# Weight, token and activation groups in a new order, with a root chain per token pair, in a gated attention and feed-forward kernel

## What was changed

- The groups' order becomes W0 0, W0 1, x 0, W0 2, W0 3, x 1, W0 4 to 6, W1, D: the x groups are the third and the sixth.
- After the attention sum, mean, variance and the eleven-step inverse root are taken for tiles 0 and 1, then again for tiles 2 and 3, in place of once for four; `normalise` waits for its pair alone.
- Jobs are ordered by token pair for the first eight chunks, then by column for all four tiles. Two lie in the slot of group 3, two in that of group 5, and two in each of the slots 6 to 11; before, 16 jobs lay in slots 7 to 15.
- `turn(0)`, `large(0)` and `move(0)` go behind the attention product, as does `amax(1)`. ctx is loaded ahead of all W0 groups but the first two.
- VectorE shares the subtraction in groups 4 and 7 (before 6 and 8), and in the 8-chunk groups behind the last W0 group as before.

```diff
--- before.py
+++ after.py
@@ -42,7 +42,7 @@
     xg = [("x", k, 0, 2 * HC) for k in range(TT // 2)]
     w1 = [("w1", h, c, n) for h in range(HC) for c, n in parts]
     dg = [("d", i, c, n) for i in range(TT) for c, n in parts]
-    groups = w0[:6] + xg + w0[6:] + w1 + dg
+    groups = w0[:2] + xg[:1] + w0[2:4] + xg[1:] + w0[4:] + w1 + dg
     units = []
     for kind, k, c0, n in groups:
         if kind in ("w0", "x"):
@@ -74,19 +74,17 @@
 
 
     COLS = [(c, min(UNIT, IC - c)) for c in range(0, IC, UNIT)]
-    JOBS = [(i, c, w) for c, w in COLS[:2] for i in (0, 1)]
-    JOBS += [(i, c, w) for c, w in COLS[2:] for i in (0, 1)]
-    JOBS += [(i, c, w) for c, w in COLS for i in (2, 3)]
+    JOBS = [(i, c, w) for t in range(0, TT, 2) for c, w in COLS[:2] for i in (t, t + 1)]
+    JOBS += [(i, c, w) for c, w in COLS[2:] for i in range(TT)]
     unit_at = {u[0:2] if u[0] in ("w0", "x") else u: first_unit[g] + j for g in range(G) for j, u in enumerate(units[g])}
-    slots = list(range(XG[0] + 1, XG[0] + 10))
-    jobs_at = {g: [n for n in range(len(JOBS)) if n * len(slots) // len(JOBS) == g - slots[0]] for g in slots}
-
-
-    ON_DVE = [XG[0], XG[1] + 1] + [g for g in range(XG[1] + 2, G) if groups[g][3] == QW]
+    jobs_at = {XG[0] + 1: [0, 1], XG[1]: [2, 3]}
+    jobs_at.update({XG[1] + 1 + n: [4 + 2 * n, 5 + 2 * n] for n in range(len(JOBS) // 2 - 2)})
+    W0_AT = [g for g in range(G) if groups[g][0] == "w0"]
+
+
+    ON_DVE = W0_AT[3::2] + [g for g in range(W0_AT[-1] + 1, G) if groups[g][3] == QW]
     SLICES = [1 if g in ON_DVE else 2 for g in range(G)]
 
-    X1_AT = {1: [0, 1], 2: [2, 3]}
-    NORM_AT = 3
     SECOND_AT = {D0 + 2 * i + 4: i for i in range(TT) if D0 + 2 * i + 4 <= G}
     MORE_BANKS = first_unit[D0 + 2]
     MOVE_FIRST = G - 2
@@ -259,14 +257,12 @@
                 sp.dma_start(xs[:, b * TB:(b + 1) * TB, :], x_d[:, b * TB:(b + 1) * TB, :]).then_inc(x_in[b], 16)
             for n, v in enumerate((s1, z1, s2, z2, g_xattn, g_ffn)):
                 sp.dma_start(prow[:, n:n + 1], v.rearrange("(a n) -> a n", a=1)).then_inc(par_in, 16)
-            sp.dma_start(w0s[:, 2:4, :], w0_d[:, 2:4, :]).then_inc(w0_in[1], 16)
             for n in range(2 * B):
                 b, part = ctx_half(n)
                 sp.dma_start(cs[:, b, part], ctx_d[:, b, part]).then_inc(ctx_sem[n], 16)
-                if n:
-                    k = n + 1
-                    sp.dma_start(w0s[:, 2 * k:2 * k + 2, :], w0_d[:, 2 * k:2 * k + 2, :]).then_inc(w0_in[k], 16)
-            for n in range(2 * B + 1, IC // 2):
+                if n == 1:
+                    sp.dma_start(w0s[:, 2:4, :], w0_d[:, 2:4, :]).then_inc(w0_in[1], 16)
+            for n in range(2, IC // 2):
                 sp.dma_start(w0s[:, 2 * n:2 * n + 2, :], w0_d[:, 2 * n:2 * n + 2, :]).then_inc(w0_in[n], 16)
             sp.dma_start(b0s[:, :], bias0.rearrange("(a n) -> a n", a=1)).then_inc(bias_in, 16)
             sp.dma_start(b1s[:, :], bias1.rearrange("(a n) -> a n", a=1)).then_inc(bias_in, 16)
@@ -449,9 +445,7 @@
             invert(0)
             dve.wait_ge(x_in[1], 16)
             spread(2)
-            divide(0)
             last = spread(3)
-            amax(1)
             dve.wait_ge(dve_step, last)
             for i in range(TT):
                 root_at[0] = gather(i)
@@ -463,7 +457,6 @@
             at_rs = mark(dve.reciprocal(rs[:, 0:1], S1))
             for n in range(3):
                 root_step(slice(0, TT), n)
-            floor_amax(1)
             dve.reciprocal(rs[:, 1:2], S2)
             dve.tensor_scalar(ss12, S1, S2, None, ALU.mult).then_inc(par_ready, 1)
             for n in range(3, 6):
@@ -474,7 +467,6 @@
             dve.tensor_copy(corner[:, 0:1], row)
             for n in range(6, 9):
                 root_step(slice(0, TT), n)
-            invert(1)
             dve.tensor_scalar(corner[:, 1:2], row, nf[:, 0:1], None, ALU.mult)
             for n in range(9, ROOT_STEPS):
                 root_step(slice(0, TT), n)
@@ -497,17 +489,54 @@
                 lift_x(b * TB)
                 lift_x(b * TB + 1)
                 if b == 0:
-                    divide(1)
+                    divide(0)
+            amax(1)
+            dve.wait_ge(tanh_ready, 1)
+            at_gain = mark(dve.tensor_scalar(att_gain[:, :], ss12, th[:, 0:1], None, ALU.mult))
+            floor_amax(1)
+
+
+            dve.wait_ge(dve_step, at_gain)
+            add_attention(0)
+            add_attention(1)
+            invert(1)
+            dve.wait_ge(x1_ready, 2)
+            spread(0)
+            last = spread(1)
+            dve.wait_ge(dve_step, last)
+            gather(0)
+            root_at[0] = gather(1)
+            for n in range(ROOT_STEPS):
+                root_step(slice(0, 2), n)
+            minus_mean(slice(0, 2))
+            divide(1)
             amax(2)
+            add_attention(2)
+            add_attention(3)
             floor_amax(2)
-
-            for g in range(G):
-                tiles = X1_AT.get(g, ())
+            dve.wait_ge(x1_ready, TT)
+            spread(2)
+            invert(2)
+            last = spread(3)
+            divide(2)
+            dve.wait_ge(dve_step, last)
+            gather(2)
+            root_at[0] = gather(3)
+            amax(3)
+            for n in range(ROOT_STEPS):
+                root_step(slice(2, TT), n)
+            minus_mean(slice(2, TT))
+            floor_amax(3)
+            amax(4)
+            invert(3)
+            floor_amax(4)
+
+            for g in range(2, G):
                 if g + 3 < G and g + 3 not in XG:
                     amax(g + 3)
                 if g + 2 < G:
                     invert(g + 2)
-                if 1 < g + 1 < G:
+                if g + 1 < G:
                     divide(g + 1)
                 if g + 3 in XG:
                     amax(g + 3)
@@ -515,23 +544,6 @@
                     floor_amax(g + 3)
                 if g in ON_DVE:
                     subtract(g)
-                if tiles:
-                    if tiles[0] == 0:
-                        dve.wait_ge(tanh_ready, 1)
-                        at_gain = mark(dve.tensor_scalar(att_gain[:, :], ss12, th[:, 0:1], None, ALU.mult))
-                        dve.wait_ge(dve_step, at_gain)
-                    for i in tiles:
-                        add_attention(i)
-                    for i in tiles:
-                        dve.wait_ge(x1_ready, i + 1)
-                        last = spread(i)
-                    if tiles[-1] == TT - 1:
-                        dve.wait_ge(dve_step, last)
-                        for i in range(TT):
-                            root_at[0] = gather(i)
-                        for n in range(ROOT_STEPS):
-                            root_step(slice(0, TT), n)
-                        minus_mean(slice(0, TT))
             for i in range(TT - 1):
                 finish(i, slice(0, H), i + 1)
             for h, cols in enumerate(HALVES):
@@ -569,7 +581,7 @@
 
             def normalise(i):
 
-                act.wait_ge(norm_ready, 1)
+                act.wait_ge(norm_ready, i // 2 + 1)
                 act.activation(xb[:, i, :], xs[:, i, :], ACT.Identity, scale=rstd[:, i:i + 1],
                                bias=nmr[:, i:i + 1]).then_inc(xb_ready, 1)
 
@@ -613,34 +625,37 @@
 
             act.wait_ge(const_ready, 1)
             act.activation(warm[:, :], ones[0:1, 0:2], ACT.Gelu)
-            large(0)
             act.wait_ge(par_ready, 1)
             act.activation(th[:, :], pc[:, 4:6], ACT.Tanh).then_inc(tanh_ready, 1)
             quant_ctx(0)
             quant_ctx(1)
             lift_ctx(0)
             lift_ctx(1)
-            move(0)
             move_q1(0)
             move_q1(1)
+            sum_rows(0)
             quant_ctx(2)
-            sum_rows(0)
             quant_ctx(3)
             lift_ctx(2)
             lift_ctx(3)
             move_q1(2)
             move_q1(3)
+            large(0)
+            sum_rows(1)
+            normalise(0)
+            normalise(1)
             large(1)
-            sum_rows(1)
-            for g in range(1, G + 1):
+            move(0)
+            large(2)
+            move(1)
+            normalise(2)
+            normalise(3)
+            for g in range(2, G + 1):
                 if g >= MOVE_FIRST:
                     move(g - 1)
-                if g == NORM_AT:
-                    for i in range(TT):
-                        normalise(i)
                 if g + 1 < G:
                     large(g + 1)
-                if 2 <= g < MOVE_FIRST:
+                if 3 <= g < MOVE_FIRST:
                     move(g - 1)
                 for n in jobs_at.get(g - 1, ()):
                     gelu(n)
@@ -711,6 +726,8 @@
                         pe.wait_ge(t_dve, ON_DVE.index(g) + 1)
                     pe.wait_ge(diag_ready, u + 1)
                     bank, before = bank_of(u)
+                    if u == 1:
+                        pe.wait_ge(arow_ready, B)
```

(5 more changed lines are left out.)

## What the kernel has to compute

```python
def fake_quant(v, s, z):                       # 0 to 255
    return (clip(round(v / s + z), 0, 255) - z) * s
def qdq(v):                                    # per row, per chunk of 128
    scale = maximum(amax(abs(v)), 1e-4) / 448
    return (v / scale).astype(float8_e4m3fn).astype(f32) * scale

x = x + tanh(g_xattn) * (fake_quant(layernorm(x)) @ fake_quant(ctx))   # ctx 2 x 512 x 512
X = layernorm(x).astype(bf16)
D = gelu(qdq(X) @ qdq(W0).T + bias0).astype(bf16)                      # 512 x 1792
E = (qdq(D) @ qdq(W1).T + bias1).astype(bf16)
x = x + tanh(g_ffn) * E
```

## Where the time went without the edit

| what | before |
|---|---|
| time, median of 3 | 112.23 us |
| profiled execution: its own time | 113.31 us |
| profiled execution: span in the trace | 110.7 us |
| VectorE busy | 84.9 us (77%) |
| TensorE matmul busy | 80.9 us (73%) |
| GpSimd busy | 75.8 us (68%) |
| ScalarE busy | 73.4 us (66%) |
| granted TensorE clock, mean of the span | 0.892 |
| DMA, 7.97 MB | mean 72 GB/s |

### Profiler output for the unedited kernel

The page is one execution under the profiler, slowest core; times in us unless marked ns, Lnnn a source line. Parts: engine busy times, 40 slices in busy tenths (PEclk is TensorE's granted clock), DMA queues, the critical chain, the costliest instruction groups (busy, mean ns, idle before and its releaser), DMA issues.

```text
span 110.7 us, 1772 instructions
## 1 busy us (share of the span) xinstructions
PE 80.9 (73%) x565; PEld 54.7 (49%) x566; DVE 84.9 (77%) x181; ACT 73.4 (66%) x119; POOL 75.8 (68%) x101
## 2 busy tenths in 40 slices
PE   0020739999840094769999999999973999999970
PEld 0010533534430083667566677675753777677740
DVE  0689999999988999999990496979769998504211
ACT  5003799998516986777264979967898689473420
POOL 4044800008998299999959469998799999999100
PEclk9999999999995555555569999999999999999999
DMA  2999999400000000000000000000000000012022
GB/s 55 381 360 309 383 377 403 190 9 0 0 6 0 0 0 0 0 0 0 0 9 3 0 0 0 0 0 6 3 0 0 0 0 6 27 67 87 7 95 95
DMA packets 4856, 7.97 MB, mean 72 GB/s; under 512 B 366, under 2 KB 2415, under 8 KB 4848
## 3 DMA queue, kind: packets, MB, share of 16 engines
q1 hardware_dynamic: 4848, 7.87, 19.9%
HBM read 6.82 MB, written 1.05 MB: 71 GB/s over the span
## 4 chain that ended last, share of the span: by engine, by line
PE 53%; DVE 24%; issue 9%; DMA 5%; ACT 5%; SPq 1%; DVEq 0%
PE fbank L738 10%; PE ebank L754 6%; DVE sbank L400 6%; PE abank L754 6%; PE abank L738 6%; PE tbank L721 6%; PE tbank L722 5%; DMA xs<-in_x 5%; DVE stats L339 3%; PE fbank L736 3%; DVE xs L348 2%; ACT big L581 2%; DVE zz L426 2%; DVE cs L426 2%; PE fbank L694 2%
## 5 line engine op out<-in xcount | busy, mean ns | idle before, releaser
L316 POOL TENSOR_TENSOR tt<-zz,big 128x512 f16<-128x512 f32 (+1 forms) x25 | 28.6, 1160 | 20.1 <-ACT big L581 20.0
L721 PE MATMUL tbank<-diag,tt 128*128 128x128 bf16 x166 | 26.5, 249 | 16.4 <-ACT w0t L599 9.1
L306 POOL TENSOR_SCALAR_AFFINE_SELECT diag<-amf 128x512 bf16<-128x512 f32 (+1 forms) x50 | 31.6, 656 | 3.8 <-DVE amf L409 3.8
L721 PEld LDWEIGHTS tbank<-diag,tt 128*128 128x128 f16 x166 | 18.3, 113 | 22.2 <-POOL tt L316 12.0
L722 PE MATMUL tbank<-diag,big 128*128 128x128 bf16 x166 | 26.6, 250 | 0.0
L581 ACT ACTIVATE big<-zz 128x1024 f16<-128x1024 f32 (+1 forms) x15 | 14.8, 984 | 9.5 <-DVE zz L426 9.5
L400 DVE TENSOR_REDUCE sbank<-w0s 128x8 f32<-128x1024 bf16 (+1 forms) x15 | 17.2, 1147 | 3.6 <-DMA w0s<-in_L_ffn_W 3.6
L722 PEld LDWEIGHTS tbank<-diag,big 128*128 128x128 f16 x166 | 18.9, 114 | 0.0
L316 POOL TENSOR_TENSOR tt<-cs,big 128x512 f16<-128x512 f32 (+1 forms) x15 | 16.2, 1093 | 2.5 <-ACT big L581 2.5
L581 ACT ACTIVATE big<-cs 128x1024 f16<-128x1024 f32 (+1 forms) x10 | 9.9, 993 | 3.1 <-DVE cs L426 3.1
L738 PE MATMUL fbank<-w0t,xt 128*128 128x512 f32 x32 | 11.4, 484 | 0.0
(11 more groups left out here) (96 smaller groups left out, 142.4 us busy)
## 6 DMA issues: line engine op xcount, KB each, us to landing
cs<-in_ctx SPq DMA_DIRECT2D x4, 512.0 KB, 7.9
w0s<-in_L_ffn_W SPq DMA_DIRECT2D x7, 256.0 KB, 8.7
w1s<-in_L_ffn_W SPq DMA_DIRECT2D x4, 448.0 KB, 9.2
xs<-in_x SPq DMA_DIRECT2D x2, 512.0 KB, 4.4
out<-xs SPq DMA_DIRECT2D x3, 256.0 KB, 2.0
out<-xs SPq DMA_DIRECT2D x2, 128.0 KB, 1.8
prow<-in_L_xattn_x_scale SPq DMA_DIRECT2D x2, 0.0 KB
prow<-in_L_xattn_x_zp SPq DMA_DIRECT2D x2, 0.0 KB
```

What stands on the lines that cost most here:

```text
L306: pool.affine_select(out=diag[:, u % DIAGS, 0:w, :], in_=src, compare_op=ALU.is_equal, fill=0.0, base=0, pattern=[[0, w], [-1, P]], channe ...
L316: pool.tensor_tensor(tt[:, g % BUFS, cols], ZZ[g % len(ZZ)][:, cols], big[:, g % BUFS, cols], ALU.subtract).then_inc(t_pool, 1)
L721: pe.matmul(dst, tt[:, q, cols], diag[:, u % DIAGS, c, :], start=True, stop=False)
```

## A guess before measuring

The limit was taken to alternate between VectorE's second normalisation, full TensorE and TensorE starved for D. 4 us earlier, less work put off and worse balance, gave 1 us later: 113.0 us, range 108.8 to 116.5.

## On the chip

Change in run time: +7.4%.

The time rises from 112.23 us to 120.63 us, the median of four runs (119.50 to 121.25). The ratio is 1.074, with a 95% interval of 1.064 to 1.084. The predicted 113.0 us, with a range up to 116.5, was too low. The ratios here leave out executions over 1.5% above the fastest of the same kernel; the traces of the kernel before, of the front alone and of the jobs put back late are of such executions, so a difference of 1 us between two traces is not secure.

A forecast was written before the change was run, and what follows sets the result against it.

The forecast's parts named there:

- an idle stretch before the jobs: TensorE before the first job: the idle stretch stays, so first jobs still run at the low clock, some 8 us earlier.
- the jobs would end near 76 us: TensorE's job slots: two jobs and a turn fill about 3.8 us each, and the jobs end near 76 us.
- 4 us earlier: Front: a divide (1.20 us) and an amax (1.21 us) leave VectorE's path; first pair's attention sum starts 4 us earlier.
- the groups left when the jobs end: Behind the jobs: seven groups (12 to 18) pass at GpSimd's pace, with little for TensorE.
- a change within 2%: Whole kernel time: chance 0.42 within 2%, against 0.26 faster and 0.32 slower by over 2%.
- seven groups between 76 and 88 us: After the jobs: groups 12 to 18 pass GpSimd before the first second-layer product, near 88 us against 86.7.
- 6 us put off: VectorE behind the attention product: three amaxes and two divides, about 6 us, now come there.
- 2 us of a second chain: VectorE's front: a second root chain adds about 2 us.
- the rest 1 us: Sum for the whole kernel: 4 us earlier, less work put off and worse balance, gives 1 us later.
- one low stretch: Clock: falls to a mean of 0.64 while TensorE idles from 31.5 to 38.6 us; first jobs still run low.
- these 20 us: Behind the first second-layer product: the 20 us are TensorE's and stay.
- The strongest way to the other side: Job slots: GpSimd and ScalarE keep up, D groups are ready, the starved 6.1 us mostly go; about 108.5 us.

The follow-up runs named there:

- the front alone: Against the kernel after: x groups back at six and seven, 16 jobs back in slots 7 to 15 in their old order; 118.9 us, 1.054 times before.
- the jobs put back late: Against the kernel after: only the jobs put back into slots 7 to 15, 16 over nine slots, in the new order of jobs; 123.28 us, no ratio given.

## Looking back

### Why the prediction was wrong

The main cause of the slowdown from 112.23 to 120.63 us is the new front. VectorE's maxima and divides of the groups behind the first were put behind the attention product, and a second root chain was set before them. So GpSimd started its fifth subtraction at 43.7 us and not at 38.1, and was idle for no longer behind the fourth than before (7.4 us for 7.6). With the front alone, and the x groups and jobs as in the kernel before, the time was already 1.054 times before (1.039 to 1.068), against 1.074 for the whole change, and the second layer began at 93.6 us, where it begins at 93.4 with the whole change and began at 86.7 before.

- **What the forecast had right.** It said that an idle stretch before the jobs stays, that the jobs would end near 76 us (they ended at 77.5), that the attention sum would start 4 us earlier (3.45), and that the groups left when the jobs end pass at GpSimd's pace with TensorE starved. All four are in the trace after. The direction of the change of time was right too, though the forecast held a change within 2% the likeliest. The first job came 5.1 us earlier (46.0 for 51.1), not 8.
- **The step that failed: seven groups between 76 and 88 us.** The forecast let the second layer begin near 88 us, 1.3 us later than before. It began at 93.4. Its own row gave GpSimd about 3 us a group, which is some 20 us for seven; it allowed 12, which at that pace is four groups, so GpSimd would have had to be three groups ahead when the jobs ended. It was one ahead: as they ended, GpSimd was starting the subtraction of the group with number 13 (counted from 0), at 76.9 us. From that one on, the six up to number 18 took 2.6 us each, and the last of them ended at 92.7 us.
- **What stood behind it: a balance that its own terms do not give.** The forecast set "4 us earlier" for attention against "6 us put off" and "2 us of a second chain" and called the rest 1 us; its own terms leave 4. Measured at the fifth divide, 10.6 us more of work and waiting lay behind the start of the attention sum, against 3.45 us won ahead of it: 7.2 us later. To the put-off work (about 6 us) and the chain (2.5) come one more maximum ahead of that divide (1.2 us) and a wait of 0.46 us, neither of which was in the forecast. The work that was put off had run while VectorE waited for the attention product, and with it gone the product came only 3.45 us sooner: 2.85 us of the wait were left, and idle. Moving just two maxima (1.2 us each) back into the wait brought the fourth subtraction 1.9 us and the second layer 1.8 us forward in the trace; the times of that kernel (1.069, 1.056 to 1.083) don't separate it from the change.
- **The second chain.** It was put at about 2 us. Put alone into the kernel before, it cost 3.0% (2.0 to 4.1%), about 3.3 us, of which the trace of one execution shows 1.4. The term was right or somewhat small. The other piece alone, the put-off work with one chain for all tiles and the new order of the loads, cost 4.3% (3.5 to 5.1%).
- **The clock.** The forecast had one low stretch. There are two: in the 16.4 us of short turns the granted clock falls to the lower level, 1.2 GHz, at about 82 us, and it stays there to 99 us. The second layer's first eight matmuls took 3.78 us for 2.11, and from its first product to 116.0 it took 22.6 us, where it had taken 20.5 us before: 2.1 us. The forecast let these 20 us stay as they were. With the front alone the low clock lasted only from 92.5 to 96 us and the second layer took 21.1 us, after the same late start. So this is a surcharge on the late start and not the main cause. The Trainium skill, page "TensorE: Matmul & The Clock Gate", section "HAM oscillation — how this bites in real kernels", tells of a kernel whose matmul batches of about 2 us lay between waits of 3 to 5 us, and whose clock fell at every wait. The trace agrees in part: the clock did fall between short batches, but the turns ahead of the fall lasted 0.9 and 1.1 us, and the waits only 1.1 us each.
- **The strongest way to the other side, 108.5 us.** It needed GpSimd not to fall behind in the job slots. It was 4.9 us late at its sixth subtraction and 9.0 at its eighth, where it waited 2.9 us for ScalarE and ScalarE 1.9 us for a job at the low clock, and it was still 8.1 us late as the jobs ended.

What remains open: the early x groups and the packed jobs together would be the other 2% or so, but the intervals with and without them meet (1.039 to 1.068 against 1.064 to 1.084), and x groups placed early were not run with the front of before. In the traces the two kernels start the second layer together, and the whole change ends it 1.2 us later (115.9 for 114.7), which goes with the longer low clock. How the front's loss splits between the put-off work, the second chain and the new order of the loads is open as well. The 2.1 us of the clock's fall are read from the stretches and were not tested by themselves.

Occupancy would not have led there. The Trainium skill, page "Perfetto Trace Analysis", section "Identifying the Most-Contended Engine", starts from the engine with the highest occupancy (TensorE judged by other measures). Here that is VectorE in both kernels, at 77% before and 73% after: the slower kernel has the lower share. What tells is where the idle time lies. The 2.85 us ahead of the attention sum stand in front of every later group; some 8 us more of VectorE's idle time, between 53 and 77 us, are waits for ScalarE.

### What to carry to other kernels

Where all engines walk a fixed list of groups in one order, line up the start of each group's step on one engine in both kernels, and take every row, not only the first and the last: the lag shows where time is lost and where it is won back, however bad the later stretches look by themselves. Work that fills a wait is free. Moved behind what is waited for, it costs its length less what the wait gets shorter by, and that remainder shows as idle time in the wait (2.85 us here). A chain of short dependent steps cost its number of steps here and not its columns, so splitting it by tiles paid for it twice.

### What the runs showed of the hardware

TensorE's granted clock fell with no long idle stretch ahead of it. Between 77.5 and 81.6 us the engine did turns of 0.9 and 1.1 us, with waits of 1.1 us behind each, and at about 82 us the clock went to the lower level, 1.2 GHz. From 82 to 93 us, with waits of 0.2 to 1.7 us between the turns, it was 0.50 of full speed, and it came back some 5 us into the long products of the second layer. At that level eight 128x512 matmuls took 3.78 us, for 2.11 us at full speed. A step of the root chain took 0.16 to 0.17 us on VectorE on two columns as on four.
